# One WKV item moved from the prologue into the first batch, and the first score tiles moved among earlier projections

**Trace summary.** How to read it: one execution, slowest core, us unless ns; L and a number is a source line. 1 busy time by engine, 2 the same in 40 slices (tenths; PEclk the granted TensorE clock), 3 DMA queues, 4 the chain that set the end, 5 groups by cost and what they waited for, 6 DMA issues and landing times. The chain is left out here.

```text
span 767.3 us, 8640 instructions
## 1 busy us (share of the span) xinstructions
PE 665.2 (87%) x2970; PEld 295.3 (38%) x2970; DVE 587.6 (77%) x854; ACT 424.4 (55%) x579; POOL 88.7 (12%) x75
## 2 busy tenths in 40 slices
PE   2266988899999999899989999899998999899996
PEld 1133443244433356243433355233433355233254
DVE  3898888797877798987877688987978798566633
ACT  3456645556564564866564564956564564544733
POOL 3132211010000111210000021110000010000000
PEclk9988989699999999999999999999999999899998
DMA  8511341034030511243140410342140410223011
GB/s 242 184 28 56 82 100 39 14 84 109 22 91 28 125 41 29 70 97 91 26 104 28 124 41 15 84 97 61 36 97 15 111 41 19 62 58 83 2 42 55
DMA packets 64475, 52.39 MB, mean 68 GB/s; under 512 B 8240, under 2 KB 49456, under 8 KB 64432
## 3 DMA queue, kind: packets, MB, share of 16 engines
q1 hardware_dynamic: 62176, 51.57, 25.9%
q10 hardware_dynamic: 2256, 0.27, 0.3%
HBM read 22.33 MB, written 4.19 MB: 35 GB/s over the span
## 5 line engine op out<-in xcount | busy, mean ns | idle before, releaser
L1457 DVE TENSOR_REDUCE maxima<-scratch 128x1 f32<-128x512 f32 x256 | 171.6, 684 | 54.2 <-PE scratch L690 50.3
L1132 ACT ACTIVATE probs<-unit 128x1024 f32<-128x1024 f32 x128 | 129.7, 1019 | 125.1 <-PE unit L707 113.4
L690 PE MATMUL scratch<-stack 96*128 96x512 f32 x256 | 144.2, 577 | 16.6 <-DVE maxima L1457 13.8
L727 PE MATMUL mix_v<-probs,v_sb 128*32 128x512 f32 x512 | 138.9, 624 | 13.1 <-ACT probs L1132 12.1
L730 PE MATMUL mix_s<-probs,sum_w 128*32 128x512 f32 x512 | 138.8, 624 | 0.0
L566 POOL TENSOR_TENSOR num<-num,kt_sb 128x512 f32<-128x512 f32 x32 | 49.7, 1553 | 548.4 <-DVE num L1319 548.4
L707 PE MATMUL unit<-stack 97*128 97x512 f32 x256 | 94.5, 453 | 4.7 <-ACT v_sb L1071 2.6
L690 PEld LDWEIGHTS scratch<-stack 96*128 96x128 f32 x256 | 48.0, 189 | 123.7 <-issue 62.9
L707 PEld LDWEIGHTS unit<-stack 97*128 97x128 f32 x256 | 45.3, 194 | 62.3 <-issue 44.1
L639 PE MATMUL unit<-wv_sb,h_all 128*128 128x512 f32 x128 | 65.4, 609 | 0.0
L627 PE MATMUL unit<-h_all,wq_sb 128*128 128x512 f32 x104 | 55.4, 614 | 4.7 <-ACT x L1054 3.2
(11 more groups left out here) (189 smaller groups left out, 1004.3 us busy)
## 6 DMA issues: line engine op xcount, KB each, us to landing
stack<-parts SPq DMA_DIRECT2D x192, 128.0 KB, 2.4
f_in<-in_fside_BxSxS SPq DMA_DIRECT2D x32, 256.0 KB, 3.1
x_in<-in_x SPq DMA_DIRECT2D x16, 256.0 KB, 3.4
x_res<-in_x SPq DMA_DIRECT2D x16, 256.0 KB, 2.8
out<-x SPq DMA_DIRECT2D x16, 256.0 KB, 2.6
wq_sb<-in_L_attn_Wq SPq DMA_DIRECT2D x1, 1024.0 KB, 6.3
wk_sb<-in_L_attn_Wk SPq DMA_DIRECT2D x1, 1024.0 KB, 8.4
ratio<-in_L_ffn_weight SPq DMA_DIRECT2D x1, 1024.0 KB, 9.6
```

What stands on the lines that cost most here:

```text
L690: nc.tensor.matmul(dst[:], head[:, 0, P * t:P * t + P], head[:, 1, :], start=True, stop=True).then_inc(full, 1)
L727: nc.tensor.matmul(mix_v[64 * pr + D * j:64 * pr + D * j + D, :], v_sb[:, t, D * h:D * h + D], probs[:, slot(g, s), j, :], start=(t == 0), ...
L1132: nc.scalar.activation(probs[:, slot(g, s)], use.mem[:], ACT.Exp, scale=SCALE).then_inc(use.free, 1)
L1457: nc.vector.tensor_reduce(maxima[:, g % 2, i:i + 1], use.mem[:], AX.X, ALU.max).then_inc(use.free, 1)
```

**Timings so far.**

- Time before, median of 3: 769.14 us (767.21 to 771.32)
- Profiled execution, its own time: 769.06 us
- Its span: 767.3 us
- TensorE busy (PE): 665.2 us, 87%
- VectorE busy (DVE): 587.6 us, 77%
- ScalarE busy (ACT): 424.4 us, 55%
- One item's work on VectorE, undisturbed, summed from the timeline: 8.9 us

**Reference program.**

```python
x = x + attn(cond(x, fside, fside, w1, u1, cond_512), Wq, Wk, Wv, Wo, ...)
x = x + ffn(cond2(x, fside, fside, w2, u2, cond_512), weight, bias)

# cond: per channel, forward and reverse scans over the 512 tokens
a = a * decay + exp(k) * v ;  b = b * decay + exp(k)
num = nf + nb - ekv + euk * v ;  den = df + db - ek + euk
out = sigmoid(r) * (num / den) * (0.8 + 0.2 * tf)

# attn
scores = q @ k.T / sqrt(32);  std = softmax(scores) @ v;  std = std @ Wo
gsa    = (qa * amp) @ ka.T, rows normalised, @ v, @ Wo
out    = (1 - blend) * std + blend * gsa

# ffn
out = x @ (sign(W) * mean|W|).T + bias
```

**Change tried.** The prologue has five items instead of six. The first batch gets rows of its own with nine items, of which five start in slots 1 to 17 at distances of four; the windows of batch 1's projections start at slot 11 instead of 8 and are shorter. The 16 score tiles of group 0 go between the products 2 to 7 of the fourth key and query projection and the first two value products, instead of between the eight value products. The first scores stand behind value product 4, and their exponential ahead of the copy of the values. In the last batch the first two input columns of the feed-forward are computed for output columns 0 and 1 first, then for 2 and 3, and each output buffer is waited for when it is first written.

```diff
-FIRST_ITEMS = 6
-BEFORE = [(-4, -2, -1, 0, 0, 1, 1, 2, 3, 4, 3, 3, 5 if n in (3, 5) else 6) for n in range(FIRST_ITEMS)]
+FIRST_ITEMS = 5
+BEFORE = [(-4, -2, -1, 0, 0, 1, 1, 2, 3, 4, 3, 3, 5 if n in (3, 4) else 6) for n in range(FIRST_ITEMS)]
...
+AT_FIRST = WITHIN[:1] + [tuple(s + k for k in (0, 2, 3, 3, 4, 4, 5, 5, 4, 6, 7, 8, 9)) for s in range(1, 18, 4)]
+AT_FIRST += [(22, 23, 24, 24, 25, 25, 26, 26, 25, 27, 28, 29, 30)] + WITHIN[6:]
...
-        plans += [[slot_of(b, k) for k in row] for row in (WITHIN if b < B - 1 else AT_LAST)]
+        plans += [[slot_of(b, k) for k in row] for row in (AT_FIRST, WITHIN, WITHIN, AT_LAST)[b]]
...
-WINDOWS = [[("v", 0, 1, 0, 4), ("qk", 1, 0, 8, 5), ("qk", 1, 1, 13, 5), ("qk", 1, 2, 18, 5), ("qk", 1, 3, 23, 4), ("v", 1, 0, 27, 5)]]
+WINDOWS = [[("v", 0, 1, 0, 4), ("qk", 1, 0, 11, 5), ("qk", 1, 1, 16, 4), ("qk", 1, 2, 20, 4), ("qk", 1, 3, 24, 3), ("v", 1, 0, 27, 5)]]
...
# TensorE
-            def feed_forward(b, parts_of=range(NT)):
+            def feed_forward(b, parts_of, columns=range(NT)):
...
-                if parts_of[0] == 0:
-                    for use in uses:
-                        least(pe, use.free, use.before)
...
-                    for o in range(NT):
+                    for o in columns:
+                        if i == 0 and o % 2 == 0:
+                            least(pe, uses[o // 2].free, uses[o // 2].before)
...
-                        if b == 0 and now == 0:
-                            first_scores(0)
...
-                    feed_forward(b)
+                    for columns in (range(NT // 2), range(NT // 2, NT)):
+                        feed_forward(b, range(2), columns)
+                    feed_forward(b, range(2, NT))
...
-            project_qk(0, 3)
-            pe.wait_ge(w_vo_in, 32)
...
-            project_v(0, 0, first_tiles)
+            project_qk(0, 3, range(2))
+            project_qk(0, 3, range(2, 2 * NT), lambda n: first_tiles(n - 2))
+            pe.wait_ge(w_vo_in, 32)
+            project_v(0, 0, lambda n: first_tiles(2 * NT - 2 + n), range(2))
             turn_inputs(23)
             turn_maxima(0, 0)
+            project_v(0, 0, products=range(2, 5))
+            first_scores(0)
+            project_v(0, 0, products=range(5, 2 * NT))
...
# ScalarE
+            score_exps(0, 0, 0)
             copy_v(0, 0)
...
# VectorE
-            slot_passed(22)
-            tile()
-            slot_passed(23, tile)
             while tiles:
                 tile()
             negate_max(0, 0)
             split(0, 1)
+            slot_passed(22)
+            slot_passed(23)
             slot_passed(24)
```

More of the change, by code:

```diff
@@ L160, in unit_order @@
     add("v", 0, 0)
+    turn = 1 - turn
     for b in range(B):
@@ L616, in turn_inputs, with project_qk @@
                     turn_item(item)
-            def project_qk(b, g, products=range(2 * NT)):
+            def project_qk(b, g, products=range(2 * NT), between=lambda n: None):
                 if products[0] == 0:
@@ L630, in project_qk @@
                         mm.then_inc(use.full, 1)
+                    between(n)
             def project_v(b, i, between=lambda n: None, products=range(2 * NT)):
@@ L785, in feed_forward @@
                             mm.then_inc(us[o // 2][1], 1)
-                    if i < NT - 2:
+                    if i < NT - 2 and columns[-1] == NT - 1:
                         mm.then_inc(h2_used, 1)
@@ L1138, in body @@
                         now = g * STEPS + s
-                        if now or b == 0:
+                        if now:
                             score_exps(b, g, s)
+                        if b == 0 and now == FORMS_AT[1] + 1:
+                            affinities_begun(0, 1)
                         slot_passed(slot_of(b, now))
@@ L1143, in body @@
                         if b == 0:
+                            if now == FORMS_AT[0] + 1:
+                                affinities_begun(0, 0)
                             for side in range(2):
-                                if now == FORMS_AT[side] + 1:
-                                    affinities_begun(0, side)
                                 if now == FORMS_AT[side] + 2:
@@ L1540, in body @@
                             now = g * STEPS + s
-                            for side in range(2):
+                            for side in (1, 0):
                                 if now == FORMS_AT[side] + 1:
@@ L1564, in body @@
                     affinities_begun(b + 1, 1)
-                    slot_passed(ends[2])
-                    affinities(b + 1, 1)
                     tiles = list(range(SM_N))
@@ L1570, in tile @@
                         row_max(b, G + 1, tiles.pop(0))
-                    tile()
+                    slot_passed(ends[2], tile)
+                    affinities(b + 1, 1)
                     splat_sums(b + 1, tile)
```

**Predicted.** Until about 101 us TensorE waits for VectorE's reductions and a serial maxima chain; afterwards TensorE is busier, VectorE close. Sum: 769.1 - 5.5 + 3 - 1.2 = 765.4 us, range 760.5 to 770.5.

**After the run.** The kernel needs nearly the same time, 0.43% more.

The changed kernel takes 773.82 us, median of 20 runs (768.77 to 778.26), against 769.88 us for the kernel before (764.77 to 773.87, 20 runs): ratio 1.0043, 95% interval 1.0025 to 1.0062. By this ratio it is slower by 3.3 us (the quotient of the two medians is 1.0051, 3.9 us, inside the same interval), where 765.4 us was forecast. The profiled execution took 773.03 us, its span is 771.3 us.

The account below looks back on a forecast made before the run.

Parts of the forecast that it names:

- 5.5 us gained: Prologue: score tiles start after two key and query products instead of eight, batch slots begin near 101 instead of 105.5 us.
- VectorE idles about 34 of 170 us there, so most fits ... I charge 3 us.: First batch: the moved item's 8.9 us of VectorE work mostly fits into idle time, at a cost of 3 us.
- the slower rival: First batch: VectorE becomes the bound, its 8.9 us and compressed projections cost TensorE idle time and clock; 773 us, slower 0.14.
- After that TensorE is the busier engine, but VectorE is close: 18.47 of 20 us in 150 to 170 us: After about 101 us: TensorE is busier, with VectorE close behind, busy 18.47 of 20 us in 150 to 170 us.
- a warmer clock in the first ones: First slots of the first batch: TensorE's clock is higher after the earlier start; counted within the 5.5 us gain.
- about 1.2 us should reach the end: Last batch's feed-forward: first four groups skip the second buffer's wait, 2.35 us idle, of which about 1.2 us is gained.

**Why the prediction was wrong.**

Main cause of the measured outcome. The kernel is 3.3 us slower because the first batch pays more for the moved item (its place, its rows and the later projection windows) than the earlier start brings. A slot is one of the 32 attention steps of a batch. In the traces the changed kernel is 6.4 us ahead at slot 1, loses 11.1 us from there to slot 24 (119.6 us instead of 108.5) and is 4.7 us behind. Items, rows and windows alone, with the old start, made the kernel 1.25% slower and lost 10.9 us in the same slots; the early score tiles alone left it at 1.0022, interval 0.999 to 1.0055. Of the 11.1 us, 10.1 lie in slots 13 to 24, and 5.7 of these in slots 13 to 16 (17.67 us instead of 11.95, at full clock in both).

What in those slots costs the time is not shown. Each engine got more work there (slots 13 to 24: VectorE from 35.3 to 44.4 us, TensorE from 44.6 to 50.6 us at full speed, ScalarE from 28.3 to 35.2 us), and neither VectorE nor TensorE alone holds them: with 6.8 us of VectorE's scans left out of them they took 57.0 us, with seven TensorE products left out 57.7 us, against 57.3 us. ScalarE's load was not tested, and no run moved the item without the windows. With the scans of the two items in slots 4 to 11 cut to 16 tokens the changed kernel fell from 1.0043 to 0.9954, 6.8 us for 8.1 us of VectorE work. So VectorE sets the pace ahead of slot 13; but there the change itself lost only 0.9 us, and slots 13 to 16 stayed at 17.67 us.

Point by point:

- "5.5 us gained" in the prologue. Right: the first exponential of scores comes 7.5 us earlier, that of slot 2 5.9 us earlier. It takes both halves, the tiles computed early by the new order and reduced early because the item is gone: with the early tiles alone the lead at slot 2 was 0.5 us, with items and rows alone 2.0 us.
- "VectorE idles about 34 of 170 us there, so most fits ... I charge 3 us." This is the step that failed. The charge was 11.1 us in slots 1 to 24 of the two traces. The repeated times bear out the size: items, rows and windows alone, with a lead of 2.0 us, cost 1.25% of 769 us, 9.6 us. One trace is uncertain by some us: with the early tiles alone, items and windows as before, the trace lost 5.7 us in these slots. The idle time was counted over the whole batch, but it does not lie where the item goes. In slots 7 to 13 VectorE was busy 26.6 of 28.8 us before; in slots 13 to 24 it had room, but the change filled the engines there together, and the stretch grew from 47.1 to 57.3 us.
- The later windows stand in the sum at nothing; they were named only as a part of the slower rival. TensorE's work in slots 7 to 13 fell from 21.8 to 16.0 us in a stretch that took 29 us with either, so nothing was saved by taking it out, and it had to be done later. That it was displaced is shown by the traces; that it costs time later is argued. Products put back from slot 8 on brought no gain (1.0078 and 1.0083), in runs that also brought in new waits. My reading is that each engine alone fills the slots with its waits for the others; no run took two loads away at once, so this is not shown.
- "After that TensorE is the busier engine, but VectorE is close: 18.47 of 20 us in 150 to 170 us". In that stretch TensorE was busy 17.64 us, less than VectorE, and at a granted clock of 0.88. TensorE is the busier engine over the batch (152.9 of 166 us against 133.1), not in the slots to which the item went.
- "a warmer clock in the first ones". Right for slots 0 to 6: before, the clock was at its lower level from 103.6 to 110.5 us, changed it is at full level from 76.2 us to 130.7 us. It was given back: TensorE idles 6.2 us in slots 7 to 10 (2.5 before) and the clock is at half from 144.3 to 161.5 us, where before it was so from 148.0 to 154.9 us. Over slots 1 to 24 TensorE's busy time times the missing share of the clock is 9.9 us against 6.1 before. The 3.8 us between them are an estimate of what the clock could cost there; how much reaches the end is not shown, as TensorE also waits for others in these slots. The Trainium skill says on "TensorE: Matmul & The Clock Gate", in "What's actually happening", that the throttled state is the default and activity releases it; the fall behind the idle slots agrees with that.
- "about 1.2 us should reach the end" from the last feed-forward. Wrong: the idle 2.35 us were filled, and as much (2.44 us) opened again before the third input column, which waits for the chain of ScalarE's gate and VectorE's parts. The stretch behind the second gate's exponential took 18.3 us before and 19.0 us after; where the clock stayed up, 17.6 us with either order. With the old order put back the kernel took 1.0041, not told apart from 1.0043.
- The slower rival (VectorE as the bound between 107 and 190 us at "90% and more", its 8.9 us and the compressed projections paid, 773 us) came out at the measured 773.8 us, but its mechanism is only partly borne out. VectorE was busy 70.0 of these 83 us before, 84%, and where the time was lost leaving out VectorE's scans changed almost nothing (57.3 to 57.0 us). That the number fits is partly luck.

The measured sum, in the two traces: 5.9 us ahead at slot 2, 4.7 us behind at slot 24, 4.1 us behind in the second batch, 3.1 us in the last one, 4.0 us at the end of the span (767.3 and 771.3 us), as the last stretch takes 0.7 us more.

**What to carry to other kernels.**

Price moved work by the stretch that it goes to, not by the engine's idle time over a phase: an engine idle 20% on average can be over 90% busy exactly in the slots that the dependencies leave for the work. When work of two engines is moved together, look whether one of them leaves a stretch that the other one holds anyway; such time is not saved, and here the slots that got the work grew. And follow one event a slot through both traces: here the lead of the head was 5.5 us at slot 13 and gone at slot 16, which names the place to look at; and an edit that speeds the kernel up at another place does not explain the loss.

**What was not expected of the hardware.**

Executions of one kernel differ by more than the change, and the longer ones have the lower TensorE clock. Over the 20 executions of the changed kernel the time goes from 768.77 us at a mean granted clock of 0.970 to 778.26 us at 0.955; a line through them gives 5.0 us for each 0.01 of mean clock. That is what goes together and not what one costs: a wait also lets the clock fall. In slots 1 to 24 of the first batch, time at the lower level was 23.9 us in the changed kernel's trace and 34.1 us in that of the kernel that differs from it only in the last batch. In slots 13 to 16 alone, identical code took 17.67 and 20.51 us, the second with the clock down for 6.8 us. A single trace can therefore not tell a term of 2 or 3 us that stands behind the clock; the repeated times can.
